# The causal convolution of a Mamba block as four diagonal products on TensorE in place of multiply-adds on VectorE

## The chip, the core and the metric

One core of a Trainium2 chip runs the whole kernel. The metric is the device time in microseconds (us) of one execution. Five engines work side by side and meet only at semaphores: TensorE (PE, matrix products into PSUM), VectorE (DVE), ScalarE (ACT), GpSimd (POOL) and SyncE (SP, which issues DMAs).

## What is computed

A cross-attention layer that is a selective state space model, and then a mixture of experts. Sizes: 4 sequences (b) of L = 512 steps; 512 inner channels in four column tiles (e) of 128; 16 states; four convolution taps.

```
x    = in_proj_w @ ctx[b]                       # (512, L)
xc   = causal convolution of x over 4 steps, one set of 4 taps per channel
u    = silu(xc + conv_b)
dt_lo, B, C = split(x_proj_w @ u)
delta = softplus(dt_proj_w @ dt_lo + dt_proj_b)
state[t] = state[t-1] * exp(delta[t] * A) + (delta[t] * u[t]) * B[t]      # 16 states per channel
y[t] = sum over states(state[t] * C[t]) + D * u[t]
x    = x + transpose(y * silu(layernorm(x)))
x    = x + mixture of 16 experts and 2 shared halves, on layernorm(x)
```

## The kernel before

The scan stage takes the first 700 us. Channels lie on the 128 partitions, time on the 512 columns. It is written by hand, engine by engine, in four rounds b; each round has four tiles e; each tile has 16 states in four quarters q of four steps r. What stands on an engine in a quarter is its function four(q).

For each state, ScalarE writes dA = exp(delta * A) into one of four PSUM banks (line 759), GpSimd multiplies delta*u by B for two states at once into dBu (line 575), VectorE runs the recurrence as a scan into hc (line 1159) and weighs it by C in place (line 1165), and TensorE adds hc to the sum yp by a product with the identity (line 968). hc, dA and dBu each hold four states, so ScalarE may be four states ahead of VectorE and TensorE up to four behind. VectorE's order in a quarter is: scan 1, weigh 0, scan 2, weigh 1, between(q), scan 3, weigh 2, scan 0 of the next quarter, weigh 3, after(q).

The work of the next sequence is threaded through the quarters. In tile e = 0 quarter q prepares tile q of sequence b+1: TensorE's in_proj (line 888) writes a bank pp0, ScalarE's conv_in copies it to xin behind three zero columns (line 682) and writes u = bias + last tap * x (line 683), VectorE's conv adds the other three taps (line 1109, three instructions, called from between(q)). ScalarE's silu_u then applies SiLU to all four tiles at once at the end of quarter 3 (line 688). TensorE's turn_y transposes y of the sequence before (line 924), VectorE's add_x adds it (line 1129). In e = 1 x_proj and its copy copy_xdbl (line 706) follow, in e = 2 dt_proj, in e = 3 SiLU of z (silu_z, line 699) and in_proj of tile 0 of sequence b+2. Each engine's queue is in order: where one waits, all behind it waits. Sequence 0 is prepared ahead of the first scan with two banks (d = 2 in the functions).

PSUM has eight banks and all are in use: four dA, two yp, two pp.

Of the kernel before, what the change touches and what calls it, by code (L numbers as in the profile page):

```python
# [100 lines left out]
def build(nc, x, ctxT, in_projT, conv_w, conv_b, x_projT, dt_projT, dt_b, A_log, D, gateT, upT, downA, downB, out):  # L101
# [4 lines left out]
    with ExitStack() as ctx:  # L106
# [50 lines left out]
        yv = sb("yv", [P, ET, L])  # L157
# [94 lines left out]
        conv_tap = sem("conv_tap")  # L252
        conv_done = sem("conv_done")
        u_ready = sem("u_ready")
# [412 lines left out]
        def _(act):  # L667
# [8 lines left out]
            def conv_in(b, e, d):  # L676

                n = e + 4 * b
                s = e % 2 if d == 2 else 0
                act.wait_ge(inproj_done, n + 1)  # L680
                wait(act, conv_done, n + 1 - d)
                act.activation(xin[:, s, TAPS - 1:], pp[s][:], ACT.Copy)
                act.activation(part(u, b, e), pp[s][:], ACT.Identity, bias=cbias[:, bass.ds(e, 1)],
                               scale=taps[:, bass.ds(e * TAPS + (TAPS - 1), 1)]).then_inc(xin_ready, 1)

            def silu_u(b):
                act.wait_ge(conv_done, 4 * b + 4)
                act.activation(u[:, b % 2], u[:, b % 2], ACT.Silu).then_inc(u_ready, 1)

            def silu_first(e):  # L690

                act.wait_ge(conv_done, e + 1)
                act.activation(u[:, 0, e], u[:, 0, e], ACT.Silu).then_inc(u_ready if e == ET - 1 else u_first, 1)
# [56 lines left out]
            def scan(b, e):  # L750
# [11 lines left out]
                def four(q):  # L762
# [13 lines left out]
                    if b + 1 < NB:  # L776
                        if e == 0 and last(q):
# [20 lines left out]
            for e in range(ET):  # L798
                conv_in(0, e, 2)
                if e:  # L800
                    silu_first(e - 1)
            silu_first(ET - 1)
# [71 lines left out]
        def _(pe):  # L874
            def in_proj(b, e, d):

                n = e + 4 * b
                if d == 2:
                    wait(pe, xin_ready, n - 1)
# [5 lines left out]
                else:  # L885
                    pe.wait_ge(xin_ready, n)
# [3 lines left out]
                mm.then_inc(inproj_done, 1)  # L890

# [20 lines left out]
            def turn_y(b, c, d):  # L912
# [10 lines left out]
                for e in range(ET):  # L923
                    mm = pe.transpose(pp[c % 2 if d == 2 else 1][:, e * P:(e + 1) * P], yv[:, e, bass.ds(c * P, P)],
# [28 lines left out]
            def scan(b, e):  # L953
# [17 lines left out]
                def four(q):  # L971
                    add(q, 0)
                    add(q, 1)
                    if e == 0:
                        if b:
                            turn_y(b - 1, q, 1)
                        if b + 1 < NB and not last(q):
                            in_proj(b + 1, q + 1, 1)
# [3 lines left out]
                    add(q, 3)  # L982
                    if e == 1 and b + 1 < NB and first(q):
# [18 lines left out]
            pe.wait_ge(ctx_in, 16)  # L1002
            for e in range(ET):
                in_proj(0, e, 2)
            pe.wait_ge(w_in, 16 * 8)
            pe.wait_ge(xin_ready, ET - 1)
# [62 lines left out]
        def _(dve):  # L1069
# [15 lines left out]
            ins.then_inc(dve_const, 1)  # L1085
            dve.wait_ge(dve_const, 3)
# [17 lines left out]
            def conv(b, e, d):  # L1104
                n = e + 4 * b
                s = e % 2 if d == 2 else 0
                dve.wait_ge(xin_ready, n + 1)
                for k in range(TAPS - 1):
                    ins = dve.scalar_tensor_tensor(out=part(u, b, e), in0=xin[:, s, k:k + L],  # L1109
                                                   scalar=taps[:, bass.ds(e * TAPS + k, 1)], in1=part(u, b, e),  # L1110
                                                   op0=ALU.mult, op1=ALU.add)
                    if k < TAPS - 2:
                        ins.then_inc(conv_tap, 1)
                        dve.wait_ge(conv_tap, n * (TAPS - 2) + (k + 1))
                ins.then_inc(conv_done, 1)

# [3 lines left out]
            def gated(n):  # L1120
# [4 lines left out]
                dve.tensor_tensor(yv[:, e, :], yp[n % 2][:], sz[:, b % 2, e, :], ALU.mult).then_inc(yv_done, 1)  # L1125
# [21 lines left out]
            def scan(b, e):  # L1147
# [33 lines left out]
                def between(q):  # L1181
                    if n and first(q):
                        gated(n - 1)
                    if b + 1 < NB:
                        if e == 0:
                            conv(b + 1, q, 1)
# [26 lines left out]
            conv(0, 0, 2)  # L1213
            conv(0, 1, 2)
            dve.wait_ge(x_in, 16)
            moments(0)
            conv(0, 2, 2)
            conv(0, 3, 2)
# [239 lines left out]
```

## Time and profile before

Time: 1504.97 us, the median of 3 runs (1495.14 to 1515.22). The profiled execution spans 1504.3 us from first to last instruction; no other time is recorded for it.

| engine | busy us | share of the span |
|---|---|---|
| PE | 1197.3 | 80% |
| DVE | 1172.2 | 78% |
| POOL | 652.1 | 43% |
| ACT | 650.6 | 43% |

The shares are means over two different stages. In the page's forty slices VectorE stands at nine tenths or more from the second slice to the eighteenth (the scan stage), and at a third to eight tenths behind it (the experts), where DMA is at nine tenths or more. Read stage by stage. "Idle before, releaser" in a row says how long the engine stood still and what ended it; a product of f32 data appears as two MATMUL records.

### The profile page before, as it was taken

The numbers are of one execution on the slowest core, as the hardware profiler recorded it, in microseconds if no ns is written. First come the engines' busy times: TensorE is split into PE (matmuls) and PEld (weight loads), VectorE is DVE, ScalarE is ACT, GpSimd is POOL, SyncE is SP. The second block draws the span as 40 slices with busy tenths as digits, with TensorE's granted clock in tenths as the row PEclk, the third lists the DMA queues.
The fourth block names the chain that finished last, engine by engine and source line by source line (L and its number), as shares of the span: only waits on it lengthen the run. The fifth ranks groups of instructions, "written<-read, shape, count | busy, mean of one in ns | idle before, by whom it ended". The sixth has DMA issues, their size and how long they took to land.

```text
span 1504.3 us, 21374 instructions
## 1 busy us (share of the span) xinstructions
PE 1197.3 (80%) x6539; PEld 699.3 (46%) x6539; DVE 1172.2 (78%) x1748; ACT 650.6 (43%) x1118; POOL 652.1 (43%) x367
## 2 busy tenths in 40 slices
PE   5767767776667776676799988699998799979995
PEld 1212122231222212221577665477776677657773
DVE  3899999899999999999576222477667678768883
ACT  5543543336334452332421111355555566556652
POOL 1655575556644576555025576222222222122222
PEclk8777787777878777777799998899999999989998
DMA  3797140013201050000787998999999999999994
GB/s 130 283 299 200 56 175 21 23 49 139 98 14 58 28 195 22 28 7 0 200 197 127 181 207 200 208 273 254 271 268 251 286 286 301 300 247 305 314 301 74
DMA packets 191214, 258.61 MB, mean 172 GB/s; under 512 B 133232, under 2 KB 133360, under 8 KB 180160
## 3 DMA queue, kind: packets, MB, share of 16 engines
q1 hardware_dynamic: 169776, 210.54, 48.1%
q0 software_dynamic: 21104, 45.95, 17.0%
q10 hardware_dynamic: 288, 1.57, 0.3%
q8 instruction: 21, 0.34, 0.1%
q14 instruction: 25, 0.20, 0.0%
HBM read 153.01 MB, written 75.92 MB: 152 GB/s over the span
## 4 chain that ended last, share of the span: by engine, by line
DMA 30%; DVE 27%; issue 16%; PE 11%; POOL 11%; ACT 2%; DVEq 1%; SPq 1%; POOLq 0%; ACTq 0%
DMA out<-yb,dest 26%; DVE hc L1159 12%; DVE hc L1165 9%; POOL dBu L575 5%; PE pu L1030 4%; POOL slots_dram L621 3%; PE yp L968 3%; DMA slots_dram<-xr,slot 2%; POOL out L634 2%; PE py L1043 2%; DVE u L1109 2%; DVE stat L1091 1%; PE pp L898 1%; PE pp L909 1%; DMA rows_dram<-row 1%
## 5 line engine op out<-in xcount | busy, mean ns | idle before, releaser
L968 PE MATMUL yp<-hc,ident 128*128 128x512 f32 x512 | 375.8, 842 | 199.1 <-DVE hc L1165 198.7
L1030 PE MATMUL pu<-xT,up_hl 128*128 128x256 f16 (+3 forms) x4608 | 464.3, 264 | 48.7 <-DVE up_hl L1227 36.4
L1030 PEld LDWEIGHTS pu<-xT,up_hl 128*128 128x128 f16 (+1 forms) x4608 | 424.3, 109 | 99.9 <-issue 48.0
L575 POOL TENSOR_TENSOR dBu<-du,Bb 128x1024 f32<-128x1024 f32 x128 | 341.6, 2670 | 253.6 <-DVE hc L1159 253.5
L634 POOL DMA_INDIRECT out<-yb,dest x111 | 186.2, 1678 | 475.2 <-DMA out<-yb,dest 367.6
L1159 DVE TENSOR_TENSOR_SCAN hc<-dA,dBu 128x512 f32<-128x512 f32 x256 | 308.3, 1209 | 31.6 <-ACT dA L759 31.3
L968 PEld LDWEIGHTS yp<-hc,ident 128*128 128x128 f32 x512 | 102.5, 242 | 451.9 <-DVE hc L1165 423.1
L1165 DVE TENSOR_TENSOR hc<-hc,Cb 128x512 f32<-128x512 f32 x256 | 310.5, 1218 | 0.0
L1043 PE MATMUL py<-dn_hl,a_hl 128*128 128x512 f16 (+1 forms) x999 | 231.4, 385 | 14.1 <-DVE yb L1258 14.1
L759 ACT ACTIVATE dA<-delta,negA 128x512 f32<-128x512 f32 x256 | 167.6, 684 | 140.2 <-DVE hc L1159 139.8
L1227 DVE SCALAR_TENSOR_TENSOR up_hl<-up_raw,up_hl 128x704 f16<-128x704 f32 x200 | 176.9, 886 | 59.0 <-ACT up_hl L819 58.6
L819 ACT ACTIVATE up_hl<-up_raw 128x704 f16<-128x704 f32 x200 | 155.7, 780 | 107.2 <-DMA up_raw<-in_upT 103.2
L1043 PEld LDWEIGHTS py<-dn_hl,a_hl 128*128 128x128 f16 (+1 forms) x999 | 97.6, 99 | 122.9 <-DVE yb L1258 15.3
L838 ACT ACTIVATE a_hl<-a 128x256 f16<-128x256 f32 (+2 forms) x192 | 74.3, 387 | 157.7 <-DVE a L1244 154.2
L832 ACT ACTIVATE sg<-pu 128x256 f32<-128x256 f32 (+2 forms) x192 | 65.8, 343 | 99.3 <-PE pu L1030 98.6
L1244 DVE SCALAR_TENSOR_TENSOR a<-pu,sg 128x256 f32<-128x256 f32 (+2 forms) x192 | 73.2, 381 | 29.9 <-ACT sg L832 28.7
L1255 DVE COPY dest<-meta 128x2 uint32 (+1 forms) x64 | 10.6, 165 | 108.6 <-DMA out<-yb,dest 108.4
L1250 DVE TENSOR_TENSOR a_hl<-a,a_hl 128x256 f16<-128x256 f32 (+2 forms) x192 | 73.5, 383 | 23.5 <-ACT a_hl L838 23.5
L1258 DVE TENSOR_SCALAR yb<-py,meta 128x512 f32<-128x512 f32 x111 | 79.8, 743 | 14.6 <-PE py L1043 13.4
L1234 DVE SCALAR_TENSOR_TENSOR dn_hl<-dn_raw,dn_hl 128x1024 f16<-128x1024 f32 x50 | 61.1, 1222 | 19.6 <-ACT dn_hl L826 19.5
L824 ACT ACTIVATE dn_hl<-dn_raw 128x1024 f16<-128x1024 f32 x50 | 52.8, 1055 | 49.6 <-PE py L1043 49.5
L621 POOL DMA_INDIRECT slots_dram<-xr,slot x64 | 62.6, 977 | 19.6 <-issue 17.7
(144 smaller groups left out, 653.5 us busy)
## 6 DMA issues: line engine op xcount, KB each, us to landing
up_raw<-in_upT SPq DMA_DIRECT2D x50, 1408.0 KB, 7.1
dn_raw<-in_downA SPq DMA_DIRECT2D x50, 512.0 KB
Bb<-bc_dram SPq DMA_DIRECT2D x16, 1024.0 KB, 4.6
Cb<-bc_dram SPq DMA_DIRECT2D x16, 1024.0 KB, 4.7
slots_dram<-pad_row SPq DMA_DIRECT2D x1, 10280.0 KB, 40.2
slots_dram<-pad_row SPq DMA_DIRECT2D x1, 10023.0 KB, 76.2
dn_raw<-in_downB SPq DMA_DIRECT2D x50, 192.0 KB
rows_dram<-row SPq DMA_DIRECT2D x16, 257.0 KB, 3.3
```

The costliest lines, as they stand in the source:

```text
L575: pool.tensor_tensor(dBu[:, s, :, :], src, Bb[:, bass.ds(q * 4 + 2 * s, 2), :], ALU.mult).then_inc(dbu_ready, 1)
L621: pool.indirect_dma_start(out=slots_dram[:, :], out_offset=bass.IndirectOffsetOnAxis(ap=slot[:, k, t:t + 1], axis=0), in_=xr[:, t, :].bitc ...
L634: pool.indirect_dma_start(out=out[:, :], out_offset=bass.IndirectOffsetOnAxis(ap=dest[:, b.s, t:t + 1], axis=0), in_=yb[:, b.s, t, :], in_ ...
L759: act.activation(dA[r][:], delta[:, b % 2, e, :], ACT.Exp, scale=negA[:, bass.ds(q * 4 + (e * DS + r), 1)]).then_inc(dA_ready, 1)
L819: act.activation(up_hl[:, b.s, 0, k, :], up_raw[:, b.s, k, :], ACT.Copy, scale=WS).then_inc(up_hi, 1)
L968: pe.matmul(yp[n % 2][:], ident[:], hc[:, r, :], start=False, stop=False, skip_group_check=True).then_inc(sum_done, 1)
L1030: mm = pe.matmul(pu[c][0:m, half * TB:half * TB + b.w], up_hl[:, b.s, w, k, half * I + at:half * I + at + m], xT[:, b.s, v * KT + k, 0:b.w ...
L1043: mm = pe.matmul(py[t][:], a_hl[0:m, b.s, v, c, t * P:(t + 1) * P], dn_hl[0:m, b.s, w, c, :], start=(j == 0), stop=(j == len(steps) - 1))
L1159: dve.tensor_tensor_scan(hc[:, r % 4, :], dA[r][:], dBu[:, (r // 2) % 2, r % 2, :], 0.0, ALU.mult, ALU.add).then_inc(scan_done, 1)
L1165: dve.tensor_tensor(hc[:, r, :], hc[:, r, :], Cf[:, bass.ds(q * (4 * L) + r * L, L)], ALU.mult).then_inc(hc_ready, 1)
L1227: dve.scalar_tensor_tensor(out=up_hl[:, b.s, 1, k, :], in0=up_raw[:, b.s, k, :], scalar=WS, in1=up_hl[:, b.s, 0, k, :], op0=ALU.mult, op1= ...
L1258: dve.tensor_scalar(yb[:, b.s, t, :], py[t][:], meta[:, bass.ds(b.m + t, 1), 0].bitcast(F32), None, ALU.mult).then_inc(y_ok, 1)
```

## The change

The taps of each column tile become four diagonal matrices tapdiag (16 of 128x128, built once by VectorE from the identity). The convolution of a tile is then four products of these diagonals with xin shifted by 0 to 3 columns, accumulated in the same bank in which the in-projection stood, after ScalarE has copied it to xin. A new step conv_out of ScalarE reads the bank, adds the bias and writes u. VectorE's conv is gone. in_proj of tile q+1 moves behind the adds of steps 2 and 3, as it shares the bank. To make room, yv is gone: y times silu(z) is written over sz. The start interleaves in-projections and convolutions.

```diff
--- before.py
+++ after.py
@@ -154,7 +154,7 @@
         sz = sb("sz", [P, 2, ET, L])
         xin = sb("xin", [P, 2, L + TAPS - 1])
         xdbl = sb("xdbl", [DR + 2 * DS, L])
-        yv = sb("yv", [P, ET, L])
+        tapdiag = sb("tapdiag", [P, ET * TAPS, P])
         xn = sb("xn", [P, 2, H])
         xnT = sb("xnT", [P, 2, H])
         row = sb("row", [P, 2, RW], F16)
@@ -249,8 +249,9 @@
         chain = sem("chain")
         inproj_done = sem("inproj_done")
         xin_ready = sem("xin_ready")
-        conv_tap = sem("conv_tap")
+        diag_ready = sem("diag_ready")
         conv_done = sem("conv_done")
+        u_pre = sem("u_pre")
         u_ready = sem("u_ready")
         u_first = sem("u_first")
         xproj_done = sem("xproj_done")
@@ -679,17 +680,22 @@
                 s = e % 2 if d == 2 else 0
                 act.wait_ge(inproj_done, n + 1)
                 wait(act, conv_done, n + 1 - d)
-                act.activation(xin[:, s, TAPS - 1:], pp[s][:], ACT.Copy)
-                act.activation(part(u, b, e), pp[s][:], ACT.Identity, bias=cbias[:, bass.ds(e, 1)],
-                               scale=taps[:, bass.ds(e * TAPS + (TAPS - 1), 1)]).then_inc(xin_ready, 1)
+                act.activation(xin[:, s, TAPS - 1:], pp[s][:], ACT.Copy).then_inc(xin_ready, 1)
+
+            def conv_out(b, e, d):
+
+                n = e + 4 * b
+                act.wait_ge(conv_done, n + 1)
+                act.activation(part(u, b, e), pp[e % 2 if d == 2 else 0][:], ACT.Identity,
+                               bias=cbias[:, bass.ds(e, 1)]).then_inc(u_pre, 1)
 
             def silu_u(b):
-                act.wait_ge(conv_done, 4 * b + 4)
+                act.wait_ge(u_pre, 4 * b + 4)
                 act.activation(u[:, b % 2], u[:, b % 2], ACT.Silu).then_inc(u_ready, 1)
 
             def silu_first(e):
 
-                act.wait_ge(conv_done, e + 1)
+                act.wait_ge(u_pre, e + 1)
                 act.activation(u[:, 0, e], u[:, 0, e], ACT.Silu).then_inc(u_ready if e == ET - 1 else u_first, 1)
 
             def silu_z(b):
@@ -774,6 +780,8 @@
                     if b == 0 and e == 0 and first(q):
                         step_log(0, 1, ET)
                     if b + 1 < NB:
+                        if e == 0:
+                            conv_out(b + 1, q, 1)
                         if e == 0 and last(q):
                             silu_u(b + 1)
                         if e == 2 and not first(q):
@@ -798,7 +806,9 @@
             for e in range(ET):
                 conv_in(0, e, 2)
                 if e:
+                    conv_out(0, e - 1, 2)
                     silu_first(e - 1)
+            conv_out(0, ET - 1, 2)
             silu_first(ET - 1)
             silu_z(0)
             copy_xdbl(0)
@@ -876,18 +886,29 @@
 
                 n = e + 4 * b
                 if d == 2:
-                    wait(pe, xin_ready, n - 1)
+                    wait(pe, u_pre, n - 1)
                 elif first(e):
                     pe.wait_ge(ctx_in, 16 * (b + 1))
                     pe.wait_ge(xdbl_ready, b)
                     pe.wait_ge(dt_read, 4)
                     wait(pe, lg_copied, b - 2)
                 else:
-                    pe.wait_ge(xin_ready, n)
+                    pe.wait_ge(u_pre, n)
                 for k in range(DM // P):
                     mm = pe.matmul(pp[e % 2 if d == 2 else 0][:], inp_w[:, k, bass.ds(e * P, P)], ctxs[:, k, :],
                                    start=(k == 0), stop=(k == DM // P - 1))
                 mm.then_inc(inproj_done, 1)
+
+            def conv(b, e, d):
+                n = e + 4 * b
+                s = e % 2 if d == 2 else 0
+                pe.wait_ge(xin_ready, n + 1)
+                if d == 2:
+                    pe.wait_ge(diag_ready, e + 1)
+                for k in range(TAPS):
+                    mm = pe.matmul(pp[s][:], tapdiag[:, bass.ds(e * TAPS + k, 1), :].squeeze(1),
+                                   xin[:, s, k:k + L], start=(k == 0), stop=(k == TAPS - 1))
+                mm.then_inc(conv_done, 1)
 
             def x_proj(b, tiles):
                 for e in tiles:
@@ -921,7 +942,7 @@
                 elif c >= 2:
                     pe.wait_ge(x2_ready, t - 1)
                 for e in range(ET):
-                    mm = pe.transpose(pp[c % 2 if d == 2 else 1][:, e * P:(e + 1) * P], yv[:, e, bass.ds(c * P, P)],
+                    mm = pe.transpose(pp[c % 2 if d == 2 else 1][:, e * P:(e + 1) * P], sz[:, b % 2, e, bass.ds(c * P, P)],
                                       ident[:])
                 mm.then_inc(yT_done, 1)
 
@@ -974,12 +995,14 @@
                     if e == 0:
                         if b:
                             turn_y(b - 1, q, 1)
-                        if b + 1 < NB and not last(q):
-                            in_proj(b + 1, q + 1, 1)
+                        if b + 1 < NB:
+                            conv(b + 1, q, 1)
                     if e == 1 and b + 1 < NB and first(q):
                         x_proj(b + 1, range(0, 2))
                     add(q, 2)
                     add(q, 3)
+                    if e == 0 and b + 1 < NB and not last(q):
+                        in_proj(b + 1, q + 1, 1)
                     if e == 1 and b + 1 < NB and first(q):
                         x_proj(b + 1, range(2, 4))
                     if e == 1 and b:
@@ -1000,10 +1023,14 @@
             pe.wait_ge(ident_ok, 1)
             pe.wait_ge(inp_in, 16)
             pe.wait_ge(ctx_in, 16)
+            for e in range(2):
+                in_proj(0, e, 2)
             for e in range(ET):
-                in_proj(0, e, 2)
+                conv(0, e, 2)
+                if e + 2 < ET:
+                    in_proj(0, e + 2, 2)
             pe.wait_ge(w_in, 16 * 8)
-            pe.wait_ge(xin_ready, ET - 1)
+            pe.wait_ge(u_pre, ET)
             x_proj(0, range(ET))
             for e in range(ET):
                 dt_proj(0, e, 2)
@@ -1083,6 +1110,10 @@
             for e in range(ET):
                 ins = dve.tensor_scalar(Ddiag[:, e, :], ident[:], Dcol[:, e:e + 1], None, ALU.mult)
             ins.then_inc(dve_const, 1)
+            for i in range(ET * TAPS):
+                ins = dve.tensor_scalar(tapdiag[:, i, :], ident[:], taps[:, i:i + 1], None, ALU.mult)
+                if i % TAPS == TAPS - 1:
+                    ins.then_inc(diag_ready, 1)
             dve.wait_ge(dve_const, 3)
 
             def moments(b):
@@ -1101,19 +1132,6 @@
                 dve.scalar_tensor_tensor(out=nmr[:], in0=mv[:, :, 0], scalar=-1.0, in1=rstd[:],
                                          op0=ALU.mult, op1=ALU.mult).then_inc(norm_ok, 1)
 
-            def conv(b, e, d):
-                n = e + 4 * b
-                s = e % 2 if d == 2 else 0
-                dve.wait_ge(xin_ready, n + 1)
-                for k in range(TAPS - 1):
-                    ins = dve.scalar_tensor_tensor(out=part(u, b, e), in0=xin[:, s, k:k + L],
-                                                   scalar=taps[:, bass.ds(e * TAPS + k, 1)], in1=part(u, b, e),
-                                                   op0=ALU.mult, op1=ALU.add)
-                    if k < TAPS - 2:
-                        ins.then_inc(conv_tap, 1)
-                        dve.wait_ge(conv_tap, n * (TAPS - 2) + (k + 1))
-                ins.then_inc(conv_done, 1)
-
             def xtile(b, c):
                 return xs[:].rearrange("p b e l -> p (b e l)")[:, bass.ds(c * H + (b % 2) * (LC * H), H)]
 
@@ -1122,7 +1140,7 @@
                 b, e = divmod(n, ET)
                 dve.wait_ge(sum_done, DS * (n + 1))
                 dve.wait_ge(sz_ready, n + 1)
-                dve.tensor_tensor(yv[:, e, :], yp[n % 2][:], sz[:, b % 2, e, :], ALU.mult).then_inc(yv_done, 1)
+                dve.tensor_tensor(sz[:, b % 2, e, :], yp[n % 2][:], sz[:, b % 2, e, :], ALU.mult).then_inc(yv_done, 1)
 
             def add_x(b, c, d):
                 dve.wait_ge(yT_done, c + (LC * b + 1))
@@ -1182,8 +1200,6 @@
                     if n and first(q):
                         gated(n - 1)
                     if b + 1 < NB:
-                        if e == 0:
-                            conv(b + 1, q, 1)
                         if e == 3:
                             if first(q):
                                 norm_scale(2 * b + 1)
@@ -1210,12 +1226,8 @@
                 quads(dve.Fori, four)
 
 
-            conv(0, 0, 2)
-            conv(0, 1, 2)
             dve.wait_ge(x_in, 16)
             moments(0)
-            conv(0, 2, 2)
-            conv(0, 3, 2)
             norm_scale(0)
             for b in range(NB):
                 for e in range(ET):
```

TensorE in e = 0 of sequence b = 1 or 2, quarters 0 and 1 (yp0 is the sum, ident times hc an add, pp0 the bank of in-projection and convolution, pp1 that of the transposes). Before:

```order
L961 MATMUL yp0<-u,Ddiag 128x512
L968 MATMUL yp0<-hc,ident 128x512 x2
L924 MATMUL pp1<-ident,yv 128x128 x4
L888 MATMUL pp0<-ctxs,inp_w 128x512 x2
L968 MATMUL yp0<-hc,ident 128x512 x4
L924 MATMUL pp1<-ident,yv 128x128 x4
L888 MATMUL pp0<-ctxs,inp_w 128x512 x2
```

After:

```order
L982 MATMUL yp0<-u,Ddiag 128x512
L989 MATMUL yp0<-hc,ident 128x512 x2
L945 MATMUL pp1<-ident,sz 128x128 x4
L909 MATMUL pp0<-xin,tapdiag 128x512 x4
L989 MATMUL yp0<-hc,ident 128x512 x2
L898 MATMUL pp0<-ctxs,inp_w 128x512 x2
L989 MATMUL yp0<-hc,ident 128x512 x2
L945 MATMUL pp1<-ident,sz 128x128 x4
L909 MATMUL pp0<-xin,tapdiag 128x512 x4
```

Four products with tapdiag stand where the in-projection of the next tile stood, and that stands two adds later.

ScalarE in e = 0 of b = 0, the last quarter and what follows (dA0 to dA3 are the exponentials of the four steps). Before:

```order
L759 ACTIVATE dA0<-delta,negA 128x512
L759 ACTIVATE dA1<-delta,negA 128x512
L682 ACTIVATE xin<-pp0 128x512
L683 ACTIVATE u<-pp0,cbias,taps 128x512
L759 ACTIVATE dA2<-delta,negA 128x512
L759 ACTIVATE dA3<-delta,negA 128x512
L688 ACT_TABLE_LOAD
L688 ACTIVATE u<-u 128x2048
L759 ACT_TABLE_LOAD
L759 ACTIVATE dA0<-delta,negA 128x512
```

After:

```order
L765 ACTIVATE dA0<-delta,negA 128x512
L765 ACTIVATE dA1<-delta,negA 128x512
L683 ACTIVATE xin<-pp0 128x512
L765 ACTIVATE dA2<-delta,negA 128x512
L765 ACTIVATE dA3<-delta,negA 128x512
L689 ACTIVATE u<-pp0,cbias 128x512
L694 ACT_TABLE_LOAD
L694 ACTIVATE u<-u 128x2048
L765 ACT_TABLE_LOAD
L765 ACTIVATE dA0<-delta,negA 128x512
```

The write of u moved from between dA1 and dA2 to behind dA3, so it stands ahead of the next quarter's dA0 and, here, ahead of SiLU's table load.

TensorE in the start. Before:

```order
L888 MATMUL pp<-ctxs,inp_w 128x512 x8
L898 MATMUL pp<-u,xp_w 48x512 x4
L909 MATMUL pp<-xdbl,dt_w 128x512 x4
L961 MATMUL yp<-u,Ddiag 128x512
L888 MATMUL pp<-ctxs,inp_w 128x512 x2
```

After:

```order
L898 MATMUL pp<-ctxs,inp_w 128x512 x4
L909 MATMUL pp<-xin,tapdiag 128x512 x4
L898 MATMUL pp<-ctxs,inp_w 128x512 x2
L909 MATMUL pp<-xin,tapdiag 128x512 x4
L898 MATMUL pp<-ctxs,inp_w 128x512 x2
L909 MATMUL pp<-xin,tapdiag 128x512 x8
L919 MATMUL pp<-u,xp_w 48x512 x4
```

Sixteen products with diagonals now stand ahead of x_proj.

## Rows read from the trace of the kernel before

**Rows 1.** Busy us by engine in two stretches; then PE clock, DMA share, GB/s

```profile
43.00:94.00 51.00, 31.01 (x45) 9.91 (x45) 50.24 (x46) 26.91 (x36) 31.34 (x14) 0.77 0.90 293
...
228.80:241.60 12.80, 9.04 (x16) 3.62 (x16) 12.50 (x13) 3.67 (x6) 8.28 (x4) 0.77 0.06 22
```

**Rows 2.** Line 1109 alone, in the start and in the scans; same columns

```profile
5.00:27.00 22.00, 8.84 (x12) 0.90 0.16 55
27.00:440.00 413.00, 33.17 (x36) 0.77 0.40 130
```

**Rows 3.** Timeline, b = 1, e = 0, quarter 0: start, us, instruction, idle before

```profile
216.64 0.60 PE L924 MATMUL pp<-ident,yv 128*128 128x128 f32 x4
...
217.08 1.88 PE L888 MATMUL pp<-ctxs,inp_w 128*128 128x512 f32 x4
...
218.37 1.22 DVE L1159 TENSOR_TENSOR_SCAN hc<-dA,dBu 128x512 f32<-128x512 f32 x1
...
219.51 0.66 DVE L1165 TENSOR_TENSOR hc<-hc,Cb 128x512 f32<-128x512 f32 x1
...
219.78 2.61 POOL L575 TENSOR_TENSOR dBu<-du,Bb 128x1024 f32<-128x1024 f32 x1 [4.71 <-DVE hc L1159]
...
221.22 1.71 DVE L1165 TENSOR_TENSOR hc<-hc,Cb 128x512 f32<-128x512 f32 x1
```

**Rows 4.** Timeline, the quarter behind it

```profile
231.57 3.21 PE L888 MATMUL pp<-ctxs,inp_w 128*128 128x512 f32 x4
...
234.90 0.60 ACT L682 ACTIVATE xin<-pp 128x512 f32<-128x512 f32 x1 [9.41 <-PE pp L888]
...
235.39 0.77 ACT L683 ACTIVATE u<-pp,cbias,taps 128x512 f32 x1
...
236.05 2.52 ACT L759 ACTIVATE dA<-delta,negA 128x512 f32<-128x512 f32 x4
```

**Rows 5.** Timeline, VectorE: last row before and first row after each round's four quarters

```profile
47.03 1.71 DVE L1165 TENSOR_TENSOR hc<-hc,Cb 128x512 f32<-128x512 f32 x1
...
92.47 2.32 DVE L1159 TENSOR_TENSOR_SCAN hc<-dA,dBu 128x512 f32<-128x512 f32 x2
...
213.93 1.69 DVE L1165 TENSOR_TENSOR hc<-hc,Cb 128x512 f32<-128x512 f32 x1
...
263.94 2.34 DVE L1159 TENSOR_TENSOR_SCAN hc<-dA,dBu 128x512 f32<-128x512 f32 x2
...
389.07 1.70 DVE L1165 TENSOR_TENSOR hc<-hc,Cb 128x512 f32<-128x512 f32 x1
...
439.11 2.34 DVE L1159 TENSOR_TENSOR_SCAN hc<-dA,dBu 128x512 f32<-128x512 f32 x2
```

**Rows 6.** Timeline, ScalarE at the end of e = 0, b = 1

```profile
248.81 1.28 ACT L688 ACT_TABLE_LOAD   x1
...
255.85 1.91 ACT L688 ACTIVATE u<-u 128x2048 f32<-128x2048 f32 x1 [5.75 <-DVE u L1109]
...
257.78 1.28 ACT L759 ACT_TABLE_LOAD   x1
```

**Rows 7.** Timeline, the start of the kernel

```profile
5.72 5.28 PE L888 MATMUL pp<-ctxs,inp_w 128*128 128x512 f32 x8 [5.72 <-DMA inp_w<-in_in_projT]
...
10.58 0.86 DVE L1084 TENSOR_SCALAR Ddiag<-ident,Dcol 128x128 f32<-128x128 f32 x4
...
14.07 0.63 ACT L693 ACTIVATE u<-u 128x512 f32<-128x512 f32 x1
...
24.31 2.91 ACT L699 ACTIVATE sz<-xs,nmr,rstd 128x512 f32<-128x512 f32 x4
...
27.12 0.57 ACT L706 ACTIVATE xdbl<-pp 48x512 f32<-48x512 f32 x1
...
42.35 1.28 ACT L759 ACTIVATE dA<-delta,negA 128x512 f32<-128x512 f32 x2
43.06 2.34 DVE L1159 TENSOR_TENSOR_SCAN hc<-dA,dBu 128x512 f32<-128x512 f32 x2 [19.25 <-ACT dA L759]
```

## The prediction

> **What bounds the kernel now.** I read the busy time by stretch first. In the scan stage, which is the first 700 us, VectorE is busy nearly all the time (50.24 of 51.00 us in the first stretch, 12.50 of 12.80 in the second), while TensorE's products fill 60 to 70% of it at a mean granted clock of 0.77, so between its two levels of 1.2 and 2.4 GHz [rows 1]. So VectorE sets the pace here, and work taken from it shortens the stage if nothing new makes it wait. After the scan stage every engine waits for its end before the expert stage, in which nothing changes: what the scan stage gains or loses goes into the total one for one.
>
> Then I read the convolution's own line. It costs 8.84 us of VectorE in the start and 33.17 us in 36 instructions inside the scans, 2.76 us for each of 12 tiles of rounds 1 to 3 [rows 2]. All 12 stand in the four quarters (q = 0 to 3) of column tile e = 0 of b = 0, 1, 2, and only these quarters change. I call them the 12 quarters.
>
> Last I read the timeline of one such quarter, to see who is ahead of whom. VectorE does scan, weighing, scan, weighing: a scan and the weighing behind it take 1.80 us (218.37 to 220.17), unless GpSimd's dBu product runs beside the weighing, which then takes 1.71 instead of 0.66 us [rows 3]. ScalarE has issued its exponentials dA up to four ahead, so its own waits (for the in-projection, 9.41 us idle) are no waits of VectorE [rows 4].
>
> **What the change removes.** From VectorE 42.0 us of multiply-adds, 33.2 of them in the 12 quarters. If nothing else moved, that and the start would be the gain.
>
> **What it adds in a quarter.** Let T be the end of weighing 1 of quarter q. Before, VectorE did the convolution itself here and went on. Now TensorE, in program order, adds hc 1, turns y (b above 0), multiplies four diagonals, and then ScalarE's conv_out reads the bank. conv_out stands in ScalarE's queue ahead of dA 0 of quarter q+1, which VectorE wants already for its scan after next, at T + 1.80 (scan 3 and weighing 2 lie between). That is a chain through three engines where there was none. Its links:
> - TensorE. A product of 512 columns in f32 is two records: the four records of an in-projection take 1.88 us at the full level with 0.17 of drain behind the last, so 0.85 us a product [rows 3], and 3.21 us at the low level [rows 4]. At full level: add 0.85, turning y 0.44 (216.64 to 217.08), four diagonal products 3.40; 4.69 us (4.25 for b = 0), to be divided by the granted clock g.
> - Waking and draining: 0.12 us for an engine to wake (in-projection ends at 234.78, ScalarE starts at 234.90), once for TensorE and once for ScalarE, and 0.17 of drain.
> - ScalarE: conv_out has the size of the bias-and-scale copy that it replaces, 0.66 us to the next start [rows 4]; dA starts 0.71 us before the scan that reads it (42.35 to 43.06) [rows 7].
> Together 1.78 + 4.69/g until scan 0 of quarter q+1. VectorE then needs 1.80 to the end of weighing 3 (uncontended: GpSimd has finished in the stall, which gives back about 1 us).
>
> There begins a second chain. in_proj(q+1) now stands behind the adds of hc 2 and 3, and it ends later than before: it starts only after weighing 3. dA 2 of quarter q+1 stands behind conv_in, which waits for it. Add 0.85 and in-projection 1.70 (2.55/g), waking twice and drain 0.41, conv_in 0.49 to the next start [rows 4], dA to scan 0.71: 1.61 + 2.55/g. VectorE has work for only 1.8 to 2.4 us of it (a scan, a weighing, add_x). Then 1.80 more to the next T. A quarter now lasts 1.78 + 1.80 + 1.61 + 1.80 = 7.0 us, plus 7.24/g (6.80/g for b = 0).
>
> In the last quarter conv_out is followed by SiLU of all of u (1.91, 1.93 to the next start) and two table loads of 1.28 [rows 6]. The first of these stood ahead of the wait before (248.81) and is now behind conv_out, so it is exposed. From T to the first scan of e = 1: 1.78 + 1.28 + 1.93 + 1.28 = 6.27, plus 4.69/g. In b = 0 one more table load (1.28) follows conv_out of quarter 0, since the logarithm stands there.
>
> **The clock.** It is what I can't read. The trace has 0.77 in the stretches of now [rows 1]; with the convolution TensorE works in longer bursts in these quarters and its share of work grows (from 3.4 + 1.7 + 0.4 to 8.9 us at full level in some 15). I take g = 0.85, between 0.77 and 1; full level everywhere and low level everywhere are the ends.
>
> The rounds before, from T of quarter 0 to the first scan of e = 1, lasted 43.7 us for b = 0 (48.74 to 92.47), 48.3 for b = 1 (215.62 to 263.94), 48.3 for b = 2 (390.77 to 439.11) [rows 5]. Now, at g = 0.85: b = 1 and 2 take 3 x 15.52 + 6.27 + 5.52 = 58.3, which is 10.0 more each; b = 0 takes 3 x 15.0 + 1.28 + 6.27 + 5.0 = 57.6, 13.8 more. Sum **+33.8**. The convolution's 33.2 us are already taken off in this, as the new rounds hold none. At g = 1 the sum is +20, at 0.77 +43, at 0.5 +98.
>
> **The start.** Before, copying x_dbl began at 27.12. Now: VectorE builds Ddiag until 11.44 (four in 0.86) and the first four diagonals until 12.3 [rows 7]; the other twelve (2.6 us) lie beside TensorE's work. TensorE has the first two in-projections at 11.0. Convolution 0 to 15.7, conv_out to 16.8 (0.29 + 0.77), in-projection 2 to 18.5, convolution 1 to 21.9, conv_out to 23.0, in-projection 3 to 24.7, convolutions 2 and 3 to 31.5, conv_out to 32.6, then the four x_proj products to 36.0 and drain, copy at 36.3; ScalarE's SiLU (0.63) and SiLU of z (2.81) end at 36.0 too. **+9.2** at full level; the stretch of now has 0.90 [rows 2], by which it would be +11; at 0.77 about +15. I take 9.2, as TensorE is nearly without a pause there.
>
> y is now written over sz and read from there: same operation, same length, nothing. Buffers: the same.
>
> Sum: 1504.3 (span of the profiled execution) + 33.8 + 9.2 = **1547 us**. The median of the runs shown, 1504.97, is 0.7 above that span; the runs spread over 1495 to 1515.
>
> **The rivals.**
> (a) Full level everywhere. Rows 3 show a quarter at the full level from end to end and rows 4 one that begins low. If the longer bursts lift the clock for good: 1504.3 + 20 + 9.2 = 1534. The Trainium skill (TensorE: Matmul & The Clock Gate, "What's actually happening") says that the throttled state is the default and that activity releases it; by that rule this rival would be the outcome. The trace agrees in part, as the mean of 0.77 is neither level.
> (b) Low level in the bursts, since TensorE still waits some 5 us in every quarter (15.5 less 8.94/0.85): +98 and at least +9, 1611. Against it: the second product group of quarter 1 went over to the full level within its burst.
> (c) Faster. One mechanism: dA 0 of the next quarter is there when VectorE wants it, so the chain costs nothing. Then 1504.3 - 33.2 + 9.2 = 1480. It decides at a chain of under 1.8 us; four products alone take 3.4 and the four-deep dA buffers don't help, because the queue of ScalarE is in order. Little speaks for it.
> (d) About equal: VectorE's stall is half as long as I reckon, because GpSimd's products and add_x go into it and weighings are no longer doubled. Two doubled weighings a quarter are worth 2.1 us, and I have them off already; at half the excess of the rounds +17 + 9 would be 1530, and with the start hidden too 1520.
>
> **How the numbers follow.** Forecast with g of 0.77 to 0.95 (1538 to 1560): 0.62. (a) 1534: 0.16. (b) 1611, or a mixture from 1575 on: 0.07. (c) 0.05. (d) 0.10. The range from 1524 to 1585 leaves out (c), half of (b) and half of (d), and some of the forecast's own error. 2% of 1505, about what a measurement of this kernel can tell from no change, is 30 us: slower means above 1535. That is the forecast, (b) and a third of (a): 0.73. Within 2%: two thirds of (a), (d): 0.21. Faster: (c), and a bit: 0.06.
>
> **What would show it.** In the profile after: VectorE idle ahead of the scan line with ScalarE's dA as releaser, some 6 us in each of the 12 quarters and some 2 us more in the middle of each; quarters of about 15.5 us from T to T; the granted clock of these stretches (g); VectorE's busy time down by about 40 us plus 3 of diagonals; TensorE's convolution line with 128 records; the copy of x_dbl at about 36 us. The prediction is wrong if VectorE doesn't wait for dA there, or if GpSimd's dBu is what it waits for.

## The result and the profile after

The changed kernel takes 1566.42 us, the median of 4 runs (1561.76 to 1571.24), against 1503.04 us before (4 runs). The ratio is 1.0406, 95% interval 1.0349 to 1.0464: slower by 4%. It lies in the range given, 19 us above the point forecast.

The page's busy line and the two VectorE lines of the scans, before and after; "idle before" comes behind the last bar. Before:

```profile
PE 1197.3 (80%) x6539; PEld 699.3 (46%) x6539; DVE 1172.2 (78%) x1748; ACT 650.6 (43%) x1118; POOL 652.1 (43%) x367
...
L1159 DVE TENSOR_TENSOR_SCAN hc<-dA,dBu 128x512 f32<-128x512 f32 x256 | 308.3, 1209 | 31.6 <-ACT dA L759 31.3
...
L1165 DVE TENSOR_TENSOR hc<-hc,Cb 128x512 f32<-128x512 f32 x256 | 310.5, 1218 | 0.0
```

After:

```profile
PE 1245.8 (80%) x6667; PEld 727.1 (46%) x6667; DVE 1115.3 (71%) x1716; ACT 649.5 (41%) x1118; POOL 648.9 (41%) x367
...
L1177 DVE TENSOR_TENSOR_SCAN hc<-dA,dBu 128x512 f32<-128x512 f32 x256 | 308.6, 1210 | 156.7 <-ACT dA L765 156.5
...
L1183 DVE TENSOR_TENSOR hc<-hc,Cb 128x512 f32<-128x512 f32 x256 | 290.4, 1139 | 0.0
```

VectorE does 57 us less, and waits 125 us more for dA. The weighings are 20 us shorter in sum (1218 to 1139 ns each), because more of GpSimd's products fall into VectorE's waits. The sum for the scan stage: 125.2 us more idle time, of which 13.2 lie ahead of the first scan; the other 112.0, less 33.2 of convolution and 20.1 of weighing, leave 58.7 us.

A landmark says the same: the last start of the line with y times silu(z), called the last y product below. Its line before and after (it ends with the first and the last start):

```profile
L1125 DVE TENSOR_TENSOR yv<-yp,sz x16: 675/678/692, 98.1 to 718.3; 128x512 f32<-128x512 f32 x16
```

```profile
L1143 DVE TENSOR_TENSOR sz<-yp,sz x16: 676/678/691, 132.5 to 786.1; 128x512 f32<-128x512 f32 x16
```

The last of them, which ends the scan stage, comes 67.8 us later: 8.7 of it by the later first scan (51.77, was 43.06), 54.6 in the rounds of e = 0 (below) and some 4.5 in the rest of the stage. The expert stage behind it, in which nothing changed, is 6.5 us shorter in this execution (779.5 against 786.0), which makes the 61.3 us between the two spans.

One changed quarter in the trace of after, the answer to [rows 3, 4] (b = 1, e = 0, from the middle of quarter 1 to the middle of quarter 2):

```profile
268.40 0.67 DVE L1183 TENSOR_TENSOR hc<-hc,Cb 128x512 f32<-128x512 f32 x1
...
270.51 3.60 PE L909 MATMUL pp<-xin,tapdiag 128*128 128x512 f32 x8
...
274.28 0.69 ACT L689 ACTIVATE u<-pp,cbias 128x512 f32 x1 [6.64 <-PE pp L909]
...
274.87 1.29 ACT L765 ACTIVATE dA<-delta,negA 128x512 f32<-128x512 f32 x2
275.77 1.22 DVE L1177 TENSOR_TENSOR_SCAN hc<-dA,dBu 128x512 f32<-128x512 f32 x1 [5.00 <-ACT dA L765]
276.91 0.67 DVE L1183 TENSOR_TENSOR hc<-hc,Cb 128x512 f32<-128x512 f32 x1
...
277.63 1.35 PE L989 MATMUL yp<-hc,ident 128*128 128x512 f32 x2 [2.66 <-DVE hc L1183]
...
278.78 3.39 PE L898 MATMUL pp<-ctxs,inp_w 128*128 128x512 f32 x4
...
282.29 0.60 ACT L683 ACTIVATE xin<-pp 128x512 f32<-128x512 f32 x1 [6.13 <-PE pp L898]
282.79 1.29 ACT L765 ACTIVATE dA<-delta,negA 128x512 f32<-128x512 f32 x2
283.69 1.23 DVE L1177 TENSOR_TENSOR_SCAN hc<-dA,dBu 128x512 f32<-128x512 f32 x1 [3.80 <-ACT dA L765]
284.83 0.67 DVE L1183 TENSOR_TENSOR hc<-hc,Cb 128x512 f32<-128x512 f32 x1
```

Read it from T = 269.07, the end of the first row. TensorE adds, transposes, multiplies the diagonals until 274.1; conv_out; dA; and the scan starts at 275.77, 6.70 us after T, 5.00 of them idle. Then the second chain: weighing 3 ends at 277.57, add, in-projection (3.39 us where rows 3 have 1.88, so mostly at the low level), conv_in, dA, and the scan at 283.69, 3.80 us idle. The next T is 285.50: the quarter lasts 16.43 us.

The three rounds as a whole (busy us of PE, PEld, DVE, ACT, POOL, then the granted clock):

```profile
57.45:126.88 69.43, 48.27 (x76) 19.00 (x76) 25.59 (x28) 19.69 (x26) 25.91 (x13) 0.79 0.98 302
251.52:314.13 62.61, 44.20 (x92) 18.89 (x92) 31.60 (x41) 16.88 (x24) 24.47 (x12) 0.87 0.05 17
442.30:505.20 62.90, 44.49 (x92) 18.93 (x92) 31.63 (x42) 16.84 (x24) 24.46 (x12) 0.86 0.05 17
```

They lasted 43.7, 48.3 and 48.3 us before [rows 5]: +25.7, +14.3, +14.6.

The start, the answer to [rows 7]:

```profile
12.79 3.67 PE L909 MATMUL pp<-xin,tapdiag 128*128 128x512 f32 x8
...
25.26 7.04 PE L909 MATMUL pp<-xin,tapdiag 128*128 128x512 f32 x16
...
36.77 0.59 ACT L712 ACTIVATE xdbl<-pp 48x512 f32<-48x512 f32 x1 [0.26 <-PE pp L919]
...
51.77 2.34 DVE L1177 TENSOR_TENSOR_SCAN hc<-dA,dBu 128x512 f32<-128x512 f32 x2 [32.43 <-ACT dA L765]
```

### The profile page after: what moved, and what is told of

Read it like the earlier page. It is cut to its first block, busy times and chain, and to the rows that moved or that the text cites. A ratio compares the mean times of both kernels' runs of the same rounds, so it can differ in the third digit from the quotient of the medians.

```text
span 1565.6 us, 21560 instructions
## 1 busy us (share of the span) xinstructions
PE 1245.8 (80%) x6667; PEld 727.1 (46%) x6667; DVE 1115.3 (71%) x1716; ACT 649.5 (41%) x1118; POOL 648.9 (41%) x367
## 4 chain that ended last, share of the span: by engine, by line
DMA 32%; DVE 19%; issue 17%; PE 17%; POOL 9%; ACT 4%; DVEq 1%; SPq 0%; POOLq 0%; ACTq 0%
DMA out<-yb,dest 29%; DVE hc L1177 9%; DVE hc L1183 7%; PE yp L989 4%; POOL dBu L576 4%; PE pp L909 4%; POOL slots_dram L622 3%; PE pp L898 2%; POOL out L635 2%; PE pu L1057 2%; ACT dA L765 2%; DMA slots_dram<-xr,slot 2%; PE pp L919 1%; PE py L1070 1%; PE pp L930 1%
## 5 line engine op out<-in xcount | busy, mean ns | idle before, releaser
L989 PE MATMUL yp<-hc,ident 128*128 128x512 f32 x512 | 366.7, 823 | 217.7 <-DVE hc L1183 217.6
L1057 PE MATMUL pu<-xT,up_hl 128*128 128x256 f16 (+3 forms) x4608 | 461.7, 263 | 44.4 <-DVE up_hl L1239 36.6
L1183 DVE TENSOR_TENSOR hc<-hc,Cb 128x512 f32<-128x512 f32 x256 | 290.4, 1139 | 0.0
L1270 DVE TENSOR_SCALAR yb<-py,meta 128x512 f32<-128x512 f32 x111 | 79.7, 743 | 11.8 <-PE py L1070 10.9
L1246 DVE SCALAR_TENSOR_TENSOR dn_hl<-dn_raw,dn_hl 128x1024 f16<-128x1024 f32 x50 | 61.1, 1222 | 18.5 <-ACT dn_hl L836 18.3
```

Source lines behind the costliest of these rows:

```text
L989: pe.matmul(yp[n % 2][:], ident[:], hc[:, r, :], start=False, stop=False, skip_group_check=True).then_inc(sum_done, 1)
L1057: mm = pe.matmul(pu[c][0:m, half * TB:half * TB + b.w], up_hl[:, b.s, w, k, half * I + at:half * I + at + m], xT[:, b.s, v * KT + k, 0:b.w ...
L1183: dve.tensor_tensor(hc[:, r, :], hc[:, r, :], Cf[:, bass.ds(q * (4 * L) + r * L, L)], ALU.mult).then_inc(hc_ready, 1)
L1270: dve.tensor_scalar(yb[:, b.s, t, :], py[t][:], meta[:, bass.ds(b.m + t, 1), 0].bitcast(F32), None, ALU.mult).then_inc(y_ok, 1)
```

## The experiments

The theory, from here on: the loss is two chains through three engines which end in dA 0 and dA 2 of a quarter, since ScalarE's queue is in order, plus a longer start. Two measures are used: the ratio of times where a kernel was timed in rounds, and the start of the last y product in the trace, which ends the scan stage (718.3 before, 786.1 after). In the same changed kernel traced again (e7) this landmark was 778.9, so differences of 7 us in it are not told apart. Of these 7, 5.6 lie in the rounds, 4.2 of them in b = 0; the time of the first scan repeats better, 51.5 to 51.9 us in all seven traces that start like the changed kernel.

**e1_start_v: the start alone.** Sequence 0's convolution back on VectorE.

```diff
-                conv_in(0, e, 2)
+                act.activation(xin[:, e % 2, TAPS - 1:], pp[e % 2][:], ACT.Copy)
+                act.activation(u[:, 0, e, :], pp[e % 2][:], ACT.Identity, bias=cbias[:, e:e + 1],
+                               scale=taps[:, e * TAPS + (TAPS - 1):(e + 1) * TAPS]).then_inc(xin_ready, 1)
...
+            pe.wait_ge(diag_ready, 1)
             x_proj(0, range(ET))
...
+            conv_v(0)
+            conv_v(1)
             dve.wait_ge(x_in, 16)
             moments(0)
+            conv_v(2)
+            conv_v(3)
```

> Sequence 0's convolution goes back to VectorE's multiply-adds, all else stays as in the changed kernel; the diagonals are built behind it, before the first scan. Theory (two added chains in the rounds plus a longer start): the copy of x_dbl comes back from 36.8 to about 27 us, the first scan from 51.8 to 43 us, and the time falls by 9 us from the changed kernel's 1566 to 1557. Rival (the start is hidden by what follows, the whole loss is in the rounds): no change, 1566.

Measured: 1564.73 us, ratio 1.0442 (1.032 to 1.0563), an interval too wide to tell 9 us. The trace: first scan at 47.77, last y product at 775.9, 10.2 us earlier. The first scan came back by 4.0 us only, through a fault of my edit: the wait for the diagonals stood ahead of x_proj, on TensorE. Another 4.9 lie in the round of b = 0 (64.5 us for 69.4), which took 65.2 in e7 too, so they can't be laid to the edit. The rows on the wait:

```profile
23.89 3.22 DVE L1242 TENSOR_SCALAR tapdiag<-ident,taps 128x128 f32<-128x128 f32 x16
...
27.41 5.33 PE L920 MATMUL pp<-u,xp_w 128*48 128x512 f32 x8 [11.90 <-DVE tapdiag L1242]
```

So this run alone settles little; e5 has the wait in a better place.

**e2_late: ScalarE's order alone.** The same instructions, conv_in and conv_out placed later in ScalarE's queue.

```diff
                     decay(q, 0)
                     decay(q, 1)
-                        if e == 0:
-                            conv_in(b + 1, q, 1)
                     decay(q, 2)
+                    if b + 1 < NB and e == 0 and not first(q):
+                        conv_out(b + 1, q - 1, 1)
                     decay(q, 3)
                         if e == 0:
-                            conv_out(b + 1, q, 1)
+                            conv_in(b + 1, q, 1)
                         if e == 0 and last(q):
+                            conv_out(b + 1, q, 1)
                             silu_u(b + 1)
```

> Only ScalarE's order changes: conv_in of tile q goes from between dA 1 and dA 2 to behind dA 3 of its quarter, and conv_out of tile q from behind dA 3 to ahead of dA 3 of the next quarter (the last tile's stays where it was). The work is the same. Theory (VectorE waits because dA 0 and dA 2 stand behind these two in ScalarE's queue): nine of twelve quarters fall from 16.4 to 20 us to about 10, so about 65 us less, near 1500; VectorE's idle time ahead of the scan falls from 157 to about 90 us or less. Rival (TensorE's added work in these quarters is itself the bound, 8.9 us at full level and 17.9 at the low one): less than half of that, 1535 or above.

Measured: 1497.20 us, ratio to the kernel before 0.9963 (0.9917 to 1.0009). The time is not told apart from that of the kernel before. The whole loss of the rounds is gone: the last y product at 710.2, 75.9 us earlier than in the changed kernel (68.7 by its second trace), with the start still 8.8 us late. The page's scan line, and the landmark:

```profile
L1178 DVE TENSOR_TENSOR_SCAN hc<-dA,dBu 128x512 f32<-128x512 f32 x256 | 308.3, 1209 | 60.2 <-ACT dA L765 58.9
...
L1144 DVE TENSOR_TENSOR sz<-yp,sz x16: 675/677/692, 101.3 to 710.2; 128x512 f32<-128x512 f32 x16
```

The stretch from T of quarter 0 to T of quarter 3, b = 1, here and in the changed kernel:

```profile
219.58:250.41 30.83, 27.89 (x72) 12.23 (x72) 30.83 (x30) 9.20 (x15) 21.95 (x10) 1.00 0.07 26
```

```profile
251.52:303.09 51.57, 36.63 (x72) 15.55 (x72) 23.50 (x29) 10.99 (x18) 20.74 (x10) 0.84 0.04 16
```

The same 72 TensorE records, in 30.8 us instead of 51.6. VectorE is busy in all of it and paces it again; TensorE, busy 27.9 of 30.8, keeps up, and its granted clock is 1.00. The rival, TensorE's work as the bound, falls.

Not all of the convolution's 33.2 us is won, though: the three rounds last 38.1, 41.9 and 41.9 us, 18.5 less than before in sum. The first three quarters of each round give 22 us. The last quarters, in which conv_out, SiLU and two table loads still stand ahead of dA 0, last 3.7 us longer than before in sum, although their three convolutions (8.3 us) are gone from VectorE: it waits 5.6, 2.8 and 2.8 us there.

**e3_one_tap: a shorter link.**

```diff
-                for k in range(TAPS):
+                used = range(TAPS) if d == 2 else (TAPS - 1,)
+                for k in used:
```

> In rounds 1 to 3 a tile's convolution has one diagonal product in place of four (the last tap's); the other three taps are left out of the computation there. ScalarE's order, all waits and the order on all queues stay. Theory (the chain through conv is on VectorE's path with its whole length): three products of 0.85 us or more, 12 times, so 31 us less at the full level, up to 40 with slower ones; near 1530. Rival (what costs is the handing over between engines and the place in the queue alone, whatever the products take): within 10 us of 1566.

One execution, 1535.7 us: last y product at 744.7, 41.4 us earlier, or 34.2 by the second trace of the changed kernel. 36 products fewer, 0.95 to 1.15 us each, where one takes 0.85 at the full level. The chain is on the path with its whole length. The scans still wait 113.0 us, 108.0 of them for dA.

**e8_out_late: the first chain moved, the second kept.**

```diff
                         if e == 0:
+                            if not first(q):
+                                conv_out(b + 1, q - 1, 1)
                             conv_in(b + 1, q, 1)
...
-                        if e == 0:
+                        if e == 0 and last(q):
                             conv_out(b + 1, q, 1)
-                        if e == 0 and last(q):
                             silu_u(b + 1)
```

> Only conv_out moves, to between dA 1 and conv_in of the next quarter; conv_in stays ahead of dA 2. So dA 0 no longer waits for the convolution, but dA 2 waits for convolution, conv_out, in-projection and conv_in, one behind the other. Theory (both chains count, the first with 5 to 7 us of idle time a quarter, the second with 3.8): by my links the new chain is 1.8 + 4.69/g + 2.6 + 1.70/g long, some 11 us at a level of 0.85, and VectorE has about 6 us of work meanwhile, so 4 to 6 us of idle in place of 9 to 12: about 40 us less, the last y product near 745 us. Rival (the second chain is the whole loss, the first hidden): no more than 10 us less.

One execution, 1539.3 us: last y product at 742.7, 36 to 43 us earlier. Idle time in a quarter now stands in one place, ahead of the scan that reads dA 2:

```profile
241.84 1.22 DVE L1178 TENSOR_TENSOR_SCAN hc<-dA,dBu 128x512 f32<-128x512 f32 x1 [3.12 <-ACT dA L765]
...
255.22 1.22 DVE L1178 TENSOR_TENSOR_SCAN hc<-dA,dBu 128x512 f32<-128x512 f32 x1 [3.99 <-ACT dA L765]
```

3.1 to 4.6 us in the first three quarters of b = 1 and 2 (3.3 to 6.0 in b = 0), where b = 1 had 5.0 to 6.5 and 3.5 to 3.8. The wait at the end of the last quarter rose meanwhile, from 2.8 to 4.5 us in b = 1 and 2. Both chains counted. Between this kernel and e2 only the distance differs, counted in dA's, between what TensorE finishes and the place in ScalarE's queue where it is read.

**e4_fill, e6_fill_timed, e7_changed_again: TensorE's level.**

```diff
                     add(q, 2)
+                    if e == 0 and b + 1 < NB and not last(q):
+                        for _ in range(2):
+                            pe.matmul(yp[n % 2][:], zeros[:], u[:, b % 2, e, :], start=False, stop=False,
+                                      skip_group_check=True)
                     add(q, 3)
```

> Two products with a matrix of zeros are added to the sum behind the add of step 2, in the first three quarters of each round, where TensorE stands idle 2 to 2.5 us before the in-projection; they end before the add of step 3 can start. Theory (the in-projection is slow, 2.6 to 3.6 us in place of 1.7 to 1.9, because TensorE fell to its low level in that idle time): the in-projections of the rounds run at the full level, 1 to 1.5 us less in each of nine quarters, so about 11 us less, near 1555. Rival (the level doesn't follow such a gap): 1566 or a few us more, as the added products can delay the add of step 3.

> e4_fill again, now timed: in its trace every in-projection of the rounds that I looked at took 1.88 us and the last y product of the scan stage began at 770.0 in place of 786.1 us, but its one time was that of the changed kernel, as its expert stage was 16 us longer. Theory (the level of TensorE's clock in the in-projection is part of the loss, and the expert stage differs from execution to execution whatever the scan stage did): 16 us under the changed kernel run beside it. Rival (the products moved the time into the expert stage): same as the changed kernel.

> The changed kernel unaltered, on the same chip as e6_fill_timed. Both theories: 1566 within 0.5%, its scan stage again at 786 us within 1 us; the expert stage behind it may differ by some us.

The in-projection alone between 43 and 700 us (busy, records, weight loads, clock of the whole stretch), in the changed kernel and in e4:

```profile
43.00:700.00 657.00, 37.67 (x48) 15.23 (x48) 0.78 0.30 99
```

```profile
43.00:700.00 657.00, 26.42 (x48) 10.67 (x48) 0.80 0.29 99
```

785 ns a record against 550. The same place in a quarter of e4:

```profile
264.32 1.02 PE L990 MATMUL yp<-hc,ident 128*128 128x512 f32 x2
...
265.18 1.88 PE L1006 MATMUL yp<-u,zeros 128*128 128x512 f32 x4
...
268.00 1.12 PE L990 MATMUL yp<-hc,ident 128*128 128x512 f32 x2 [0.94 <-DVE hc L1189]
...
268.96 1.88 PE L899 MATMUL pp<-ctxs,inp_w 128*128 128x512 f32 x4
...
272.37 1.23 DVE L1183 TENSOR_TENSOR_SCAN hc<-dA,dBu 128x512 f32<-128x512 f32 x1 [2.11 <-ACT dA L766]
```

With idle time of 0.94 us instead of 2.66 ahead of the add, the in-projection takes 1.88 us and VectorE's wait is 2.11 instead of 3.80. In all nine quarters with filler, in both traces, the in-projection took 1.88 us and the wait in the middle was shorter, mostly by 1.7 us (1.4 to 2.7). But the low level turns up elsewhere: in one quarter of b = 1 the diagonals took 4.9 and 5.0 us in the two traces, in place of 3.6, and the wait ahead of scan 0 behind them 6.7 us in place of 5.0. Nor is the idle time all that counts: in b = 0 of e4, 2.05 and 2.37 us of it stayed ahead of the add, and the in-projection took 1.88 all the same.

The last y product starts at 770.0 and 763.4 in the two traces with filler, at 786.1 and 778.9 without: 15.8 us between the means, by kernels that each scatter by 7. The times tell less. e4's single execution took 1567.3, where I had expected 1555. The timed runs gave 1.0334 (1.0292 to 1.0376) with filler and 1.0397 (1.0347 to 1.0447) for the changed kernel beside it, medians of 1567.1 and 1578.3 us in place of the 16 us expected between them, and the intervals overlap. The direction fits and the traces show the mechanism; how much of it reaches the total isn't settled. Both my statements on e7 missed: the scan stage repeats within 7 us, not 1, and the time came out 0.8% above 1566, not within 0.5% (the kernel before was slower beside it too, 1513.6 us, and the ratio is that of the first result).

**e5_both: e2's order, and the start on VectorE with the wait behind dt_proj.**

```diff
             x_proj(0, range(ET))
             for e in range(ET):
                 dt_proj(0, e, 2)
+            pe.wait_ge(diag_ready, 1)
```

> Both at once: ScalarE's order of e2_late in the rounds, and sequence 0's convolution on VectorE, this time with TensorE's wait for the diagonals behind dt_proj, so that x_proj does not stand behind the building of the diagonals as it did in e1. Theory: the first scan starts at 43 us (before: 43.06) in place of 51.9, the rounds are those of e2_late, so the scan stage ends near 701 us in place of e2's 710.2, and the time is 1497 less 9, 1488: some 1 to 1.5% under the kernel before. Rival (the start is hidden in what follows): 1497, no difference from e2_late.

Measured: 1494.58 us, against 1513.58 for the kernel before beside it, ratio 0.9879 (0.9835 to 0.9923). First scan at 43.25, last y product at 700.0:

```profile
L1183 DVE TENSOR_TENSOR_SCAN hc<-dA,dBu 128x512 f32<-128x512 f32 x256 | 308.3, 1209 | 41.1 <-ACT dA L766 40.2
...
L1149 DVE TENSOR_TENSOR sz<-yp,sz x16: 675/678/692, 92.5 to 700.0; 128x512 f32<-128x512 f32 x16
```

So the last y product comes 10.2 us earlier than in e2. 8.7 of it is the start, at the first scan; the rounds repeat within 0.2 us, so nothing behind hides the start. This version is 1.2% faster than the kernel before, a small gain, but the interval lies wholly below 1. The change pays in the rounds once its results are read far enough behind, and with the start left on VectorE.

## Why the prediction came out as it did

- **What bounds, and that the loss is additive: right.** VectorE paced the rounds; what its work lost, its waits more than gave back. What e2 and e5 took from the rounds and the start came out at the end of the scan stage. That it goes into the total one for one holds only as far as the expert stage repeats, and this lay anywhere from 778 to 805 us.
- **The first chain: right.** From T to the next scan I had 7.30 us for b = 1; the trace has 7.82, 6.70 and 8.22, 7.58 in the mean. Idle time of 5.0 to 6.5 us with dA as releaser was what I had named; not so the last quarters, where it was 2.8 in b = 1 and 2 and not some 6.
- **The second chain: the mechanism right, the term mis-sized.** This is the step that failed: "1.61 + 2.55/g" with g = 0.85 gave 4.6 us; the trace has 6.11, 6.12 and 5.77. One level for the whole quarter was the mistake, not its mean: the rounds of b = 1 and 2 had 0.87 and 0.86. The diagonals ran nearly all at the full level (3.6 to 3.8 us for eight records in b = 1), while add and in-projection, behind 2.3 to 2.7 us of idle time, took 4.5 us from start to end, where e4 has 2.8. So they ran mostly at the low level. e4 shows what the idle time has to do with it: with it filled, the in-projection is fast. It is not the whole rule: the add of the first chain stands behind 1.6 to 2.5 us of idle time, and in b = 1 it ran at the low level in two quarters (2.07 and 2.08 us) and at the full level in the other two (1.12 us). What decides there stays open. The fixed part was short by 0.2 too: inside the loop a scan starts 0.90 us after its dA (282.79 to 283.69), where I had 0.71 from the first scan of all.
- **b = 0: mis-sized for the same reason and two more.** 13.8 foreseen, 25.7 measured. The mean level was lower too, 0.79 and not 0.85: the diagonals took 5.59, 4.12, 4.52 and 4.28 us there, and a second table load came into the chain, in quarter 1, where I had counted the one in quarter 0:

```profile
83.68 0.69 ACT L689 ACTIVATE u<-pp,cbias 128x512 f32 x1 [7.63 <-PE pp L909]
84.38 1.28 ACT L765 ACT_TABLE_LOAD   x1
85.67 1.30 ACT L765 ACTIVATE dA<-delta,negA 128x512 f32<-128x512 f32 x2
86.59 1.22 DVE L1177 TENSOR_TENSOR_SCAN hc<-dA,dBu 128x512 f32<-128x512 f32 x1 [7.41 <-ACT dA L765]
```

  It stands in the loop body, and so comes once for each pass. It was there before as well, hidden by dA's that were ready; whatever loses that cover must be counted anew.
- **Last quarters: right.** 11.8 foreseen for b = 1, 11.0 measured (303.09 to 314.13). **The start: right.** 9.2 foreseen; 8.7 measured at the first scan, in the changed kernel against the kernel before and in e2 against e5.
- **Not foreseen:** 4.5 us in the rest of the scan stage, where nothing was changed. No run was made on it, and the cause stays open. In the other traces with the convolution on TensorE the same stretches take from 0.3 us less to 3.3 more than before, so most of the 4.5 is of the size by which they scatter.
- **The sum.** Rounds 54.6 instead of 33.8, start 8.7 instead of 9.2, the rest of the stage 4.5 instead of 0, experts -6.5 instead of 0: the 61.3 between the spans. The scan stage alone grew by 67.8 where 43.0 was foreseen; that the experts took 6.5 less in this execution brought the total nearer to the forecast, and that was luck.
- **The rivals.** (a), full level everywhere, did not happen, but its rule did: by the Trainium skill (TensorE: Matmul & The Clock Gate, "What's actually happening") activity releases the throttle, and e2 shows 1.00 where TensorE was busy 27.9 of 30.8 us, the changed kernel 0.84 at 36.6 of 51.6. (b) low level everywhere: no. (c), faster, asked for a dA that is there in time. With this order it wasn't; e2 and e5 make just this true by the order alone in the first three quarters of each round, but for about 1 us twice in b = 0, and not in the last quarters. e5 ends under the kernel before, as that rival had it, and e2 isn't told apart from it; neither reaches the 24 us that it gave. (d): GpSimd's products did move into the waits, 20 us of weighing less, of which my sum held about 25 (12 quarters at 2.1). The Trainium skill (GPSIMD Engine Reference, "Specifications") has the two engines' SBUF interfaces shared, with contention for VectorE instructions with two SBUF inputs. The trace agrees: a weighing, both inputs in SBUF, takes 0.66 us alone and 1.70 beside dBu; a scan, with one input in PSUM, takes 1.21 in either case. The three parts of the chance for slower add up to 0.74, where 0.73 stands.

## What to carry to other kernels

Work moved off the bounding engine is free only if its result is also read late: place each reading instruction so far down the reader's in-order queue that the bounding engine has more work in hand than the chain is long; here moving two instructions of ScalarE, one by two exponentials and the other by three, was worth 69 to 76 us of the scan stage, more than the change itself. Price a chain burst by burst, not by the mean clock: here the short products behind a wait were most of what the mean had hidden. And look at what a loop body holds besides the work (table loads) when its cover goes.

## What was unexpected

- Two products with zeros, 1.88 us of useless work in a gap, made the in-projections behind it shorter by three tenths (785 to 550 ns a record), so that the scan behind them came 1.7 us earlier.
- The expert stage, the same in all kernels here, lasted from 778 to 805 us in the traces (span less last y product: 778.0 in e1 and e2, 779.5 in the changed kernel, 786.0 before, 795.2 and 805.1 in e4 and e6, 793.1 in e5). That is more than most effects studied here; for single executions the landmark at the end of the scan stage says more than the time. What makes it vary stays open.
